# An eight-core hybrid transformer kernel: split projections, 336 columns in the first expert block, the second attention's bias as a product, and a new order of router and gate work

**Profile.** One profiled execution on the slowest core, in us unless ns is written; L12 is line 12 of the kernel. 1 busy time (PEld: TensorE's weight loads), 2 busy tenths in 40 slices (PEclk: granted clock), 3 DMA queues, 4 the chain that ended last, 5 costly groups with the idle time before them and its releaser, 6 DMA issues.

```text
span 287.6 us, 7194 instructions; the slowest of 8 cores (282.5 to 287.6 us)
## 1 busy us (share of the span) xinstructions
PE 257.2 (89%) x2835; PEld 225.5 (78%) x2835; DVE 190.4 (66%) x482; ACT 116.9 (41%) x277; POOL 74.1 (26%) x114
## 2 busy tenths in 40 slices
PE   8799687799599999999999769788898999999994
PEld 3457556789599999899899636666688999999993
DVE  3518556849776748777665998759548766756553
ACT  4135440633344533333347637365532434333331
POOL 1303634503425700010452257635300000000000
PEclk9799987689799999999999999689999999999999
DMA  7791624160000020000003000100000000010001
GB/s 185 226 339 37 162 63 114 41 164 2 0 2 1 2 82 0 2 0 2 3 7 68 0 0 13 48 0 2 2 1 2 1 2 0 0 39 0 3 0 38
DMA packets 8697, 11.89 MB, mean 41 GB/s; under 512 B 1430, under 2 KB 4791, under 8 KB 8664
## 3 DMA queue, kind: packets, MB, share of 16 engines
q1 hardware_dynamic: 7900, 11.22, 14.1%
q10 hardware_dynamic: 764, 0.23, 0.5%
HBM read 10.00 MB, written 0.52 MB: 37 GB/s over the span
## 4 chain that ended last, share of the span: by engine, by line
PE 71%; DVE 16%; issue 6%; ACT 3%; POOL 2%; ACTq 1%; DVEq 0%; POOLq 0%
PE f_out L754 16%; PE f_gate L754 15%; PE f_up L754 14%; PE a_qkv L607 6%; PE a_att L636 2%; PE b_pT L1301 2%; DVE f_mid L826 2%; PE b_yT L1324 2%; DVE f_mid_lo L832 2%; PE a_att L647 2%; PE a_s L622 1%; PE b_wo L1340 1%; PE f_misc L993 1%; PE b_s L1288 1%; ACT f_mid_hi L816 1%
## 5 line engine op out<-in xcount | busy, mean ns | idle before, releaser
L816 ACT CAST f_mid_hi<-f_mid 128x256 fp32r<-128x256 f32 (+1 forms) x64 | 27.3, 426 | 75.3 <-DVE f_mid L826 75.3
L754 PE MATMUL f_out<-w_hi,f_mid_hi 128*128 128x256 f32 x144 | 41.7, 290 | 6.9 <-DVE f_mid_lo L832 6.2
L832 DVE TENSOR_TENSOR f_mid_lo<-f_mid,f_mid_hi 128x256 fp32r<-128x256 f32 (+1 forms) x64 | 28.9, 451 | 27.0 <-ACT f_mid_hi L816 26.7
L826 DVE TENSOR_TENSOR f_mid<-f_up,f_silu 128x256 f32<-128x256 f32 (+1 forms) x64 | 28.6, 447 | 22.8 <-ACT f_silu L808 16.1
L712 POOL TENSOR_TENSOR w_lo<-stage,w_hi 128x512 fp32r<-128x512 f32 x24 | 30.9, 1308 | 48.0 <-ACT w_hi L707 48.0
L754 PE MATMUL f_out<-w_lo,f_mid_hi 128*128 128x256 f32 x144 | 40.9, 284 | 0.0
L754 PE MATMUL f_out<-w_hi,f_mid_lo 128*128 128x256 f32 x144 | 40.8, 283 | 0.0
L808 ACT ACTIVATE f_silu<-f_gate 128x256 f32<-128x256 f32 (+1 forms) x64 | 25.8, 403 | 28.5 <-PE f_gate L754 28.5
L846 DVE SCALAR_TENSOR_TENSOR x<-f_out,w_fin,x 128x256 f32<-128x256 f32 x72 | 33.7, 478 | 2.6 <-PE f_out L754 1.3
L754 PEld LDWEIGHTS f_out<-w_hi,f_mid_hi 128*128 128x128 f32 x144 | 27.4, 190 | 8.7 <-issue 5.1
L754 PEld LDWEIGHTS f_out<-w_hi,f_mid_lo 128*128 128x128 f32 x144 | 27.6, 191 | 0.0
(11 more groups left out here) (185 smaller groups left out, 607.5 us busy)
## 6 DMA issues: line engine op xcount, KB each, us to landing
stage<-in_pieces SPq DMA_DIRECT2D x24, 256.0 KB, 6.5
aa_wa<-in_wa SPq DMA_DIRECT2D x1, 768.0 KB, 8.1
out<-x SPq DMA_DIRECT2D x4, 128.0 KB, 1.7
x<-in_x SPq DMA_DIRECT2D x1, 384.0 KB, 4.2
lowA<-in_lowA SPq DMA_DIRECT2D x1, 384.0 KB, 10.6
lowB<-in_lowB SPq DMA_DIRECT2D x1, 384.0 KB, 12.0
pb_w<-in_wb SPq DMA_DIRECT2D x1, 384.0 KB, 4.0
at_vw<-pb_v SPq DMA_DIRECT2D x4, 96.0 KB, 2.2
```

The lines of the kernel that those rows point to most:

```text
L754: ins = pe.matmul(out_ap, a, b, start=(n == 1), stop=(n == 3 * len(pairs)))
L816: act.copy(f.mid_hi[s % MIDS][:, cols], f.mid[s % 2][:, cols]).then_inc(f.hi_done, 1)
L826: dve.tensor_tensor(f.mid[s % 2][:, cols], f.up_ps[s % 2][:, cols], f.silu[s % 2][:, cols], ALU.mult).then_inc(f.mid_done, 1)
L832: dve.tensor_tensor(f.mid_lo[s % MIDS][:, cols], f.mid[s % 2][:, cols], f.mid_hi[s % MIDS][:, cols].bitcast(F32), ALU.subtract).then_inc(f ...
```

**Old kernel.**

- time, median of 3: 289.56 us (288.08 to 291.8)
- the profiled execution's own time: 289.44 us
- its span on the slowest core: 287.6 us
- spans of the eight cores: 282.5 to 287.6 us
- mean granted TensorE clock, by core: 0.947 to 0.964
- busy TensorE, VectorE, ScalarE, GpSimd: 89%, 66%, 41%, 26%
- chain that ended last: PE 71%, DVE 16%, issue 6%, ACT 3%, POOL 2%

**Reference program.**

```python
x = x + attn_a(layernorm(x))   # 16 heads of 16, causal inside groups of 32 tokens; heads 8..15 on tokens shifted by 16
x = x + ffn(layernorm(x))
x = x + attn_b(layernorm(x))   # 16 q heads, 4 kv heads, rotary positions, window of 64, first 16 tokens seen by all
x = x + ffn(layernorm(x))      # same weights

# ffn
weights = router(x, Wr)        # sigmoid, zone, exp, top-2 fallback -> (tokens, 8)
gate = einsum('btd,edf->ebtf', x, Wg); up = einsum('btd,edf->ebtf', x, Wu)   # experts 0, 1 with low-rank terms
mid = silu(gate) * up          # 256 wide per expert
out = einsum('ebtf,efd->ebtd', mid, Wd)
return einsum('bte,ebtd->btd', weights, out)

# attn_b
q = x @ Wq + bq; kv = x @ Wkv + bkv        # 384 columns in all, with bias
scores -> masked -> softmax -> @ v -> @ Wo + bo
```

**Change tried.** What it does, by part:

- First attention: each projection is issued in two halves, one ahead of each half of the weighted values; projections run one tile further ahead (that of tile 2 before the loop). For the last two turns of the loop two zero matmuls of 512 columns (`spin`) stand ahead of each half.
- The 16 tokens that all queries see (META) are moved by a DMA inside x, from rows 32..47 to 48..63 of tile 0, once its first attention is done. The first block of the first feed-forward then starts at column 48 and not 32 (336 columns and not 352); the statistics of tile 0 wait for that DMA.
- Routers: the last five of the weights' operations become `dve_shares` and move one step later; the exponentials move behind that step's `dve_lo`; the statistics and the normalization of the next block move two steps later, the splits of weights on ScalarE by two steps.
- Second attention: the bias of q, k and v is added by one more product on TensorE (ones x bias, prepared on GpSimd); the result, and the transposed values `yT`, leave PSUM by copies on ScalarE and not on VectorE. Zero matmuls stand ahead of the first four `pe_transpose_p`. The first gates and ups of the second feed-forward are woven in with the last two units of the attention.

```diff
-BLOCKS_1 = (((0, 1, 2), META_AT), ((3, 4), 0))
+META_TO = META_AT + META
+BLOCKS_1 = (((0, 1, 2), META_TO), ((3, 4), 0))
...
+    def dve_shares(self):
+        dve, v = self.nc.vector, self.part
         self.link(dve.scalar_tensor_tensor(v("fb_w"), self.per_token("w_sum"), 1e-8, v("fb"), ALU.is_lt, ALU.mult))
...
+    def sp_move_meta(self):
+
+        sp, x = self.nc.sync, self.keep["x"]
+        sp.wait_ge(self.x_added, 1)
+        sp.dma_start(x[META_TO:META_TO + META, 0, :], x[META_AT:META_AT + META, 0, :]).then_inc(self.meta_moved, 16)
...
-    def pe_project(self, i):
+    def pe_project(self, i, s):
         pe = self.nc.tensor
-        if i == 1:
+        if i == 1 and s == 0:
             pe.wait_ge(self.xt_saved, len(self.SETS) * DC)
             pe.wait_ge(self.pad_set, 1)
-        if i >= 2:
+        if i >= 2 and s == 0:
             pe.wait_ge(self.qkv_saved, i - 1)
-        for s in range(2):
-            o = self.qkv_ps[i % 2][:, s, 0:QKV_A]
-            a = i * P + s * SHIFT
-            pe.matmul(o, self.ones[:], self.bias[:, s, :], start=True, stop=False)
-            for c in range(DC):
-                ins = pe.matmul(o, self.xT[:, c, a:a + P], self.wa[:, s, c, :], start=False, stop=(c == DC - 1))
-        ins.then_inc(self.qkv_ready, 1)
+        o = self.qkv_ps[i % 2][:, s, 0:QKV_A]
+        a = i * P + s * SHIFT
+        pe.matmul(o, self.ones[:], self.bias[:, s, :], start=True, stop=False)
+        for c in range(DC):
+            ins = pe.matmul(o, self.xT[:, c, a:a + P], self.wa[:, s, c, :], start=False, stop=(c == DC - 1))
+        if s == 1:
+            ins.then_inc(self.qkv_ready, 1)
...
-    def pe_weigh_values(self, i):
+    def pe_weigh_values(self, i, half):
         pe = self.nc.tensor
-        pe.wait_ge(self.pT_ready, i + 1)
-        if i >= 2:
-
-            pe.wait_ge(self.y_ready, i - 1)
-        pe.sem_inc(self.keep["passed"], 1)
-        for h in range(HEADS):
+        if half == 0:
+            pe.wait_ge(self.pT_ready, i + 1)
+            if i >= 2:
+
+                pe.wait_ge(self.y_ready, i - 1)
+            pe.sem_inc(self.keep["passed"], 1)
+        for h in range(half * HALF_H, (half + 1) * HALF_H):
             for g in self.groups:
                 ins = pe.matmul(self.o_ps[i % 2][g, h, :], self.probsT[g, h, :], self.v1[i % self.RING][g, h, :],
                                 start=True, stop=True)
-        ins.then_inc(self.o_ready, 1)
+        if half:
+            ins.then_inc(self.o_ready, 1)
...
+    def pool_bias(self):
+
+        pool, bias, st, lo = self.nc.gpsimd, self.bias, self.bias_st, slice(BIAS_ROWS - 1, BIAS_ROWS)
+        pool.memset(bias[:].bitcast(F32), 0.0).then_inc(self.bias_zero, 1)
+        pool.wait_ge(self.w_in, 32)
+        pool.wait_ge(self.bias_zero, 1)
+        pool.tensor_copy(bias[0:1, :], st[0:1, :]).then_inc(self.bias_hi, 1)
+        pool.tensor_copy(bias[lo, :], st[lo, :]).then_inc(self.bias_hi, 1)
+        pool.wait_ge(self.bias_hi, 2)
+        pool.tensor_tensor(bias[lo, :], st[lo, :], bias[lo, :].bitcast(F32), ALU.subtract).then_inc(self.bias_hi, 1)
+        pool.wait_ge(self.bias_hi, 3)
...
         if i == 0:
             pe.wait_ge(self.w_in, 32)
+            pe.wait_ge(self.bias_hi, 3)
+            pe.wait_ge(self.set_done, 3)
+        if i >= 1:
+
+            pe.wait_ge(self.qkv_saved, i)
+        pe.matmul(self.qkv_ps(i), self.ones[:], self.bias[:], start=True, stop=False)
         pe.wait_ge(self.xT_saved, i + 1)
-        if i >= 1:
-
-            pe.wait_ge(self.qkv_saved, i)
         for c in range(DC):
-            ins = pe.matmul(self.qkv_ps(i), self.xT[i % 2][:, c, :], self.w[:, c, :], start=(c == 0), stop=(c == DC - 1))
+            ins = pe.matmul(self.qkv_ps(i), self.xT[i % 2][:, c, :], self.w[:, c, :], start=False, stop=(c == DC - 1))
         ins.then_inc(self.qkv_ready, 1)
+
+    def act_qkv(self, i):
+        act, s = self.nc.scalar, i % 2
+        act.wait_ge(self.qkv_ready, i + 1)
+        if i >= 2:
+
+            act.wait_ge(self.v_done, i - 1)
+            act.wait_ge(self.cos_done, i - 1)
+        act.copy(self.qkv[s][:], self.qkv_ps(i)).then_inc(self.qkv_saved, 1)
...
-        dve.tensor_tensor(self.qkv[s][:], self.qkv_ps(i), self.bias[:], ALU.add).then_inc(self.qkv_saved, 1)
...
-    def dve_save_yT(self, i):
-
-        dve = self.nc.vector
-        dve.wait_ge(self.o_ready, i * self.U + self.U)
+    def act_save_yT(self, i):
+
+        act = self.nc.scalar
+        act.wait_ge(self.o_ready, i * self.U + self.U)
         if i >= 1:
-            dve.wait_ge(self.wo_ready, i)
-        dve.tensor_copy(self.yT[:].rearrange("p r c t -> p c r t"),
+            act.wait_ge(self.wo_ready, i)
+        act.copy(self.yT[:].rearrange("p r c t -> p c r t"),
...
-    def pe_transpose_p(self, u):
+    def pe_transpose_p(self, u, zeros=0):
         pe, s = self.nc.tensor, u % self.RING
+        if u >= 1:
+
+            pe.wait_ge(self.pT_saved, u)
+        spin(pe, self.keep, self.pT_ps[:, 0:512], zeros)
         pe.wait_ge(self.p_ready, u + 1)
...
+                proj.pool_bias()
...
-                    if 1 <= s < 7:
-                        pieces.act_hi(a.PIECES_A + s - 1)
-                    if 7 <= s < 10:
-                        pieces.act_hi(PIECES - MERGED + 2 * (s - 7))
-                        pieces.act_hi(PIECES - MERGED + 2 * (s - 7) + 1)
+                    if 3 <= s < 9:
+                        pieces.act_hi(a.PIECES_A + s - 3)
+                    if 9 <= s < 12:
+                        pieces.act_hi(PIECES - MERGED + 2 * (s - 9))
+                        pieces.act_hi(PIECES - MERGED + 2 * (s - 9) + 1)
...
+                        if s == 5 + 2 * i:
+                            proj.act_qkv(i)
...
+                    if i == 2:
+                        dve.wait_ge(a.meta_moved, 16)
+                        x1.dve_statistics(0)
                         dve.wait_ge(a.x_added, i)
-                        x1.dve_statistics(i - 1)
+                        x1.dve_statistics(1)
...
-                    if s == 2:
-                        x1.dve_exponentials()
                     if s == 12:
                         y1.dve_distance()
                     if s == 13:
@@ -1685,19 +1730,24 @@
                         y1.dve_exponentials()
                     if s == 15:
                         y1.dve_weights()
+                        y1.dve_shares()
                     e1.dve_lo(0, s)
                     if s == 0:
                         x1.dve_distance()
                     if s == 1:
                         x1.dve_ranks()
                     if s == 2:
+                        x1.dve_exponentials()
                         x1.dve_weights()
-                    if s >= 2:
+                    if s == 3:
+                        x1.dve_shares()
+                        e1.dve_add_unit(0)
+                    if s >= 3:
                         e1.dve_add_unit(s - 2)
-                    if s == 2:
+                    if s == 4:
                         dve.wait_ge(a.x_added, TILES)
                         y1.dve_statistics(0)
-                    if s == 5:
+                    if s == 7:
...
-                    if u in (3, 5):
-                        at.dve_save_yT(u // 2 - 1)
                     if u + 2 < NU:
                         at.dve_max(u + 2)
                         at.dve_subtract(u + 2)
@@ -1746,27 +1794,24 @@
                         proj.dve_rotate(LATE_A)
                     if u == 1:
                         proj.dve_cos(LATE_B)
-                        proj.dve_rotate(LATE_B)
                     if u + 1 < NU:
                         at.dve_sum(u + 1)
+                    if u == 1:
+                        proj.dve_rotate(LATE_B)
                     if u in (4, 5):
                         at.dve_residual(u - 4)
                         dve.wait_ge(at.x_added, u - 3)
                         x2.dve_statistics(u - 4)
-                    if u == 6:
+                    if u == 5:
...
-                at.dve_save_yT(3)
...
-                            x2.dve_exponentials()
...
                         if b == 0 and s == 2:
+                            x2.dve_exponentials()
                             x2.dve_weights()
-                        if b == 1 or s >= 2:
+                        if b == 0 and s == 3:
+                            x2.dve_shares()
+                            e2.dve_add_unit(n - 3)
+                        if b == 1 or s >= 3:
                             e2.dve_add_unit(n - 2)
...
-                a.pe_project(0)
+                a.pe_project(0, 0)
+                a.pe_project(0, 1)
                 a.pe_transpose_x(1)
-                a.pe_project(1)
+                a.pe_project(1, 0)
+                a.pe_project(1, 1)
                 pe.wait_ge(a.mask_set, 2)
                 a.pe_scores(0)
+                a.pe_project(2, 0)
+                a.pe_project(2, 1)
                 pe.wait_ge(a.ones_set, a.RING)
```

(108 more changed lines are left out.)

4 lines of the change are left out of this document (1 added, 3 removed).

**Effect.** Run time went up by 1.5%.

The changed kernel takes 294.17 us (median of 4; 293.64 to 294.54), the kernel before 289.75 us (288.08 to 291.8): ratio 1.0148, 95% interval 1.008 to 1.0215. It is slower by about 1.5%, where 280.2 us had been forecast.

A forecast was written before the change was run, and what follows sets the result against it. TensorE, busy 89% of the span, was taken to set the end. Gains of 1.4, 3, 2, 3.5 and 1 us sum to 10.9 us; less new waits, 289.6 - 9.4 = 280.2 us, range 274.5 to 286.5 us.

The forecast's parts named there:

- Sixteen columns fewer in the first expert block: First feed-forward: 16 of 352 columns are 0.007 us per gate product; 16 steps x 12 products make 1.4 us, called certain.
- The router's chain spread over three steps: First feed-forward: most of TensorE's 2.98 us wait for VectorE and the low clock behind it should go, 3 of 4.4 us.
- Split projections and zero products in the first attention: First attention: projections between halves and zero products shorten idle time against some 5 us of lower-clock cost; 2 us gained.
- VectorE relieved of two additions and four copies: Second attention: VectorE loses some 2.5 us of work; part of the 3.5 us counted for this stretch.
- Gates woven in at the attention's end: Second attention: gates fill the last unit's wait; part of the same 3.5 us, with no size of its own.
- The second feed-forward, 1 us by the new order: Second feed-forward: of 3.0 us of TensorE's waits for VectorE, the new order should take 1 us.
- The strongest way to slower: Attentions' low clock and waits stay, zero products and token move add work, later weight splits delay gates: 291 us; slower by over 2% 0.04.
- GpSimd sets the pace in the attentions: Both attentions: low clock and waits may stay where GpSimd and instruction issue set the pace; part of the 291 us case.

**Why the prediction was wrong.**

**The main cause.** The prediction had summed 9.4 us of gains to 280.2 us, and the kernel took 294.2 us. The change moved four copies of the second attention's transposed values from VectorE to ScalarE, and that made the kernel slower. With these four copies back on VectorE and all the rest as changed, the kernel took 288.2 us, 0.988 of the kernel before (0.981 to 0.996); with them on ScalarE 294.2 us, 1.015 (1.008 to 1.022). The kernel before with these copies alone moved took 299.2 us, 1.027 of itself unchanged (1.019 to 1.035).

These copies are 5.9 us of the 14.0 us between forecast and measurement. The other 8 us are gains that did not come: even without the copies on ScalarE, 288.2 us lie above the forecast range of 274.5 to 286.5 us. The terms are taken one by one below.

**How it costs.** Not by the copy's own time: it is 0.35 to 0.39 us on ScalarE and 0.37 to 0.43 us on VectorE. It costs by its place in ScalarE's order. The second attention works in eight units, 0 to 7, and there are four copies, one for two units each. The second copy stands behind the exponential of unit 7, and that waits for the maximum and the subtraction of unit 7. TensorE stands 3.75 us for it, in the weighted values of unit 4, and then runs 32 products in 1.92 us and not 1.09, since the granted clock has fallen: 0.74 from 190 to 203 us, where the same 103 matmuls had 1.00 before. With this one copy moved ahead of the exponential the second attention went from 60.4 to 56.5 us; with all four on VectorE it was 52.3 us (53.0 before). Of the remaining 4.2 us, 1.8 are the first copy, behind three other copies: TensorE stands 1.8 us for it in the weighted values of unit 2, which the profile calls "issue", and which is gone when the copies are on VectorE. Another 1.0 us is what the second copy still costs when it stands ahead of the exponential of unit 7 (a wait of 1.45 us against 0.45), 0.3 us are the third (1.47 against 1.14), and the last 1.1 us I put down to the lower clock, to which some cores fall behind these waits. No run moved the first copy alone.

The Trainium skill, page "TensorE: Matmul & The Clock Gate", section "Architectural detail: the array is 16× 32×32, not 1× 128×128", says that ScalarE's and VectorE's queues are strictly first in, first out. The trace agrees: the copy had its input for over 5 us (weighted values at 189.77 us, copy at 196.08 us) and did not pass the exponential.

**Step by step.**

- Sixteen columns fewer in the first expert block, 1.4 us: right, a little too high. In the changed kernel the twelve gate and up products of a step, of 336 columns, start within 1.70 us (89.75 to 91.45), before, of 352, within 1.76 us (93.10 to 94.86). That is 0.0055 us less for each product, by my estimate some 1.0 us for 192.
- The router's chain spread over three steps, 3 us of a 2.98 us wait and the low clock behind it: right in kind, too high. The wait became 1.45 us, now for the addition to x, and a new one of 0.73 us for the merge; the clock was 1.00 from 70 to 85 us, where before it was 0.66 from 75 to 80. The first feed-forward went from 102.2 to 99.0 us; it gained 3.1 us, columns included, where 4.4 us were forecast, so about 2 us of the 3 are there.

```profile
73.26 0.36 PE L767 MATMUL f_out<-w_hi,f_mid_hi 128*128 128x256 f32 x1 [1.45 <-DVE x L859]
78.21 1.13 PE L699 MATMUL f_misc<-lowB,lowA 64*128 64x256 f32 x8 [0.73 <-DVE stage L711]
```

- Split projections and zero products in the first attention, 2 us: wrong. With TensorE's old order put back in this part the stretch was 44.2 us, against 45.2 us with the new one, and 44.4 us in the kernel before. The clock rose all the same (from 40 to 50 us 0.90 in the mean of the cores, against 0.68 with the old order). I had priced the low clock as if every slow matmul lay on the path.
- VectorE relieved of two additions and four copies, as part of 3.5 us gained in the second attention: this is the step that failed most. It counted what VectorE is relieved of and never asked which instructions the copy would stand behind on ScalarE, nor how soon TensorE wants it. In this part VectorE had no shortage of time late in the attention: it stood idle 3.2 us ahead of the maximum of unit 6 before, and 5.2 us after. The stretch became 7.3 us longer. Without the four copies on ScalarE it is 0.7 us shorter than before, and holds one more group of up products (0.7 us): some 1.4 us, not 3.5. Of the wait for GpSimd, from which this term set out, most only moved: the one for the division fell from 5.1 to 1.8 us, the one for the parts of q rose from 0.2 to 2.3 us. The bias as a product, the copies of q, k and v on ScalarE and the zero products are in these 1.4 us together; no run takes them apart.
- Gates woven in at the attention's end, in the same term: right in kind. With the old end put back in the changed kernel it took 300.9 us, and the stretch 3.9 us more; this is with the copies on ScalarE, and part of it is their wait covered.
- The second feed-forward, 1 us by the new order: wrong. The first addition to x now stands one step later, behind the weights' last five operations, and the output products of a step wait for it:

```profile
224.27 0.88 DVE L859 SCALAR_TENSOR_TENSOR x<-f_out,w_fin,x 128x256 f32<-128x256 f32 x2 [0.18 <-DVE w_fin L327]
```

```profile
224.90 0.36 PE L767 MATMUL f_out<-w_hi,f_mid_hi 128*128 128x256 f32 x1 [1.89 <-DVE x L859]
```

TensorE's waits there are 3.7 us, against 3.0 before and 3.0 with the old order put back in this part. With the old order the stretch took 75.2 to 75.4 us on all eight cores. With the new one it took 75.8 us on three, whose clock held behind the wait, and 77.2 to 77.3 us on the five whose clock fell. So the new order costs 0.5 us, and 2.0 us where the clock falls.

**The strongest way to slower** that the prediction named (zero products and new work on the path, later splits of weights) was not what made the kernel slower: with the four copies back on VectorE all of it together is 0.988 of the kernel before. Its remark that GpSimd sets the pace in the attentions holds in part (4.1 of 5.3 us of waits stayed). It looked at engines and loads, not at the order on ScalarE.

The Trainium skill, page "Perfetto Trace Analysis", section "Optimizing Scalar/DVE Operations", says that moving work from VectorE to ScalarE may make sense if VectorE is saturated. Its condition was not met in the late units, by the idle times above, and this case shows what the move costs there.

**What to carry to other kernels.**

Before a short copy moves to a less busy engine, write down what stands ahead of it in that engine's order and what each of those waits for; a 0.35 us copy behind an exponential cost TensorE 3.75 us and then its clock. A copy that frees a PSUM tile for the next products belongs ahead of all work of later units. And where a low clock is to be cured, first find out if the slow matmuls end anything: in the first attention the clock rose from 0.68 to 0.90 over 10 us and the time stayed.

**What the runs showed of the hardware.**

- The wait for the second copy costs twice: 3.75 us of idle time, then 1.92 us for 32 products of 1.09 us, 1.06 us for two products of 0.60 us, 1.92 us for eight transposes of 1.04 us, until about 202 us. These are the two levels of TensorE's clock (1.2 and 2.4 GHz); after a wait of 1.45 us at the same place, with the copy ahead of the exponential of unit 7, the products ran at 1.09 us.
- The same wait can end with or without a fall of the clock. Behind the 1.8 us for the first copy the 32 products took 1.92 us on four cores of the changed kernel and 1.09 us on the other four; the second attention took 61.3 to 61.4 us on the first four and 59.2 to 59.9 us on the others. Behind the 1.9 us for x in the second feed-forward the clock fell on five cores and held on three.
- "issue" in the waits of TensorE can be a wait for another engine: 1.80 us of it in the weighted values of unit 2 went away when the copies went back to VectorE. The 1.3 to 2.3 us of "issue" inside the weighted values of the first attention I did not explain; they are there with either order.
